# A hybrid block on eight cores: TensorE's order in the loop over segments, fill operands in its waits, rates solved in one run, and the first fold of the transitions on GpSimd

## The diff under test

TensorE applies the states before it makes the steps, and does the first reads of a turn between the maps and their sums; the rates are turned one segment later, in segments 3 and 4, and the reads follow in pairs in segments 5 to 7. From segment 2 on, each turn ends with 20 multiplications of a constant 128 x 256 bf16 operand whose result is not used, 14 more stand before the last states. The groups of the norms are (4, 2, 2) segments in place of (4, 3, 1), and the end of the layer is reordered on TensorE, ScalarE and VectorE. The solve of the rates takes both halves of the chunks in one operation, into one semaphore step. The fold of level 1 goes from VectorE, where it stood between the steps 19 to 22, to GpSimd. The memsets of QS and KS stand around the unfold. The tile E lies in LQK instead of GAM.

```diff
         MAPS_AT = 4
-        FOLD_AT = 19
-
-
-        RATES_TURNED = {2: range(0, 4), 3: range(4, 8)}
-        READ_OUT = {4: (0, 1), 5: (2, 3), 6: (4,), 7: (5,), 8: (6,)}
-        READ_AT = {(3, 7): 0, (4, 1): 1, (4, 7): 2, (5, 1): 3, (5, 7): 4, (6, 7): 5, (7, 7): 6}
+
+
+        RATES_TURNED = {3: range(0, 4), 4: range(4, 8)}
+        READ_OUT = {5: (0, 1), 6: (2, 3), 7: (4, 5), 8: (6,)}
+        READ_AT = {(4, 6): 0, (5, 0): 1, (5, 6): 2, (6, 0): 3, (6, 6): 4, (7, 0): 5, (7, 6): 6}
+        FILLED, LAST_FILLED = 20, 14
...
-        VEC_BANK, SQUARES_BANK = (3, 2), (3, 1)
+        VEC_BANK, SQUARES_BANK = (3, 0), (3, 0)
...
-            E = GAM[:].rearrange("p c t s -> p (c t s)")[:, 0:HALVES_N * P].rearrange("p (n x) -> p n x", x=P)
+            E = LQK[:].rearrange("p w d t -> p (w d t)").rearrange("p (n x) -> p n x", x=P)
...
-        NORM_GROUPS = ((0, 4), (4, 7), (7, 8))
-        GROUP_AT = (0, 0, 3)
+        NORM_GROUPS = ((0, 4), (4, 6), (6, 8))
+        GROUP_AT = (0, 0, 2)
...
-                pe.wait_ge(rates_solved, u + 1)
+                    pe.wait_ge(rates_solved, 1)
...
             for g in range(1, SEG + 1):
-                if g < SEG:
-                    steps_of_segment(g)
-                if g + 1 < SEG:
-                    maps_of_segment(g + 1)
-                    sums_of_segment(g + 1)
                 if g == 2:
                     pe.wait_ge(qw_loaded, 2 * 16 * SEG)
                     pe.wait_ge(a_read, R_MEAN)
                 if g > 1:
                     states_applied(g - 2)
+                if g < SEG:
+                    steps_of_segment(g)
+                if g + 1 < SEG:
+                    maps_of_segment(g + 1)
                 if g == SEG - 1:
                     norms(0)
+                if g == SEG:
+                    spread_rates(0)
+                    norms(1)
                 for k in RATES_TURNED.get(g, ()):
                     rates_by_token(k, g - 1)
-                for k in READ_OUT.get(g, ()):
+                for k in READ_OUT.get(g, ())[0:1]:
                     reads_of_segment(k, g - 1)
-
-            spread_rates(0)
+                if g + 1 < SEG:
+                    sums_of_segment(g + 1)
+                for k in READ_OUT.get(g, ())[1:]:
+                    reads_of_segment(k, g - 1)
+                if 1 < g < SEG:
+                    pe.wait_ge(columns_moved, g)
+                    keep_running(pe, MAP_BANK[g % 2], FILLED)
+
             bias_in(0)
             pe.wait_ge(wout_ready, 3)
             project(0)
+            keep_running(pe, SPREAD_BANK[1], LAST_FILLED)
             states_applied(SEG - 1)
+            spread_rates(1)
+            reads_of_segment(SEG - 1, SEG)
             pe.wait_ge(state_made, CHUNKS)
+            pe.wait_ge(roots_made, 2)
             pe.wait_ge(vec_squared, 1)
             vector_products(lambda rows, e: ones[rows, 0:1], 1, VS, SQUARES_BANK)
-            norms(1)
-            pe.wait_ge(a_read, R_SQUARES + 1)
+            pe.wait_ge(by_head, SEG)
+            norms(2)
+            pe.wait_ge(a_read, R_SQUARES)
             vector_products(lambda rows, e: awout[rows, 1 + e, :], P, V0, VEC_BANK)
-            reads_of_segment(SEG - 1, SEG)
-            spread_rates(1)
-            pe.wait_ge(by_head, SEG)
             bias_in(1)
-            norms(2)
             spread_rates(2)
...
-                    if g == SEG - 2:
-                        square_reads(0)
-                        roots(0)
-                if (g, c) == (SEG - 1, 2):
+                if (g, c) == (SEG - 2, 2):
+                    square_reads(0)
+                if (g, c) == (SEG - 2, 6):
+                    roots(0)
+                if (g, c) == (SEG - 1, 1):
                     wide_rates(0)
+                    square_reads(1)
+                if (g, c) == (SEG - 1, 5):
+                    roots(1)
+            states_by_head(SEG - 1)
+            wide_rates(1)
             act.wait_ge(pool_steps, 2)
             act.activation(VS, V0, ACT.Square).then_inc(vec_squared, 1)
-            states_by_head(SEG - 1)
-            square_reads(1)
+            square_reads(2)
             act.wait_ge(a_read, R_SQUARES)
             act.activation(vss[:], vss[:], ACT.Sqrt).then_inc(to_dve, 1)
-            roots(1)
+            roots(2)
+            wide_rates(2)
...
-            wide_rates(1)
             vectors_scaled(0)
             vectors_scaled(1)
-            square_reads(2)
-            roots(2)
-            wide_rates(2)
...
                 if g == 0:
-                    v.wait_ge(pool_scaled, POOL_QD)
+                    v.wait_ge(qw_loaded, 2 * 16 * SEG)
...
-            fold_ops = fold(v, link, 1)
...
-                if n == FOLD_AT:
-                    v.wait_ge(tree_in, 1)
-                if FOLD_AT <= n < FOLD_AT + 4:
-                    next(fold_ops)
-                if n == FOLD_AT + 4:
-                    v.nop().then_inc(tree_in, 1)
-                if c == 5 and g:
+                if c == 4 and g:
                     values_in(g - 1)
                 if (g, c) in READ_AT:
                     own_heads(READ_AT[g, c])
-                if (g, c) == (SEG - 1, 0):
+                if (g, c) == (SEG - 2, NC - 1):
                     rates(0)
-                if (g, c) == (SEG - 1, 6):
+                if (g, c) == (SEG - 1, 5):
                     norm_reads(0)
             states_turn(SEG - 1)
+            rates(1)
             values_in(SEG - 1)
+            norm_reads(1)
+            own_heads(SEG - 1)
             v.wait_ge(a_full, F_SQUARES)
             for half in range(HALVES):
                 ins = v.tensor_scalar(vss[:, half * SH // P:(half + 1) * SH // P],
                                       PS[:, SQUARES_BANK[half], 0:SH // P], 1.0 / D, A_EPS, ALU.mult, ALU.add)
             ins.then_inc(a_read, 1)
             add_half(0)
-            rates(1)
             ans.wait()
             v.reciprocal(rrms[:], vss[:]).then_inc(rates_made, 1)
-            own_heads(SEG - 1)
-            norm_reads(1)
+            rates(2)
             vectors_added(0)
-            rates(2)
+            norm_reads(2)
             vectors_added(1)
-            norm_reads(2)
             add_half(1)
             v.wait_ge(x_raw, NCH)
...
-        def solve_rates(eng, link, room, u, done):
-
-            cs = slice(u * HALF, (u + 1) * HALF)
+        def solve_rates(eng, link, room, done):
+
             for r in range(C - 1, 0, -1):
                 n = C - r
-                pv = room[:, u * SH:u * SH + HALF * n * r].rearrange("p (c t s) -> p c t s", c=HALF, t=n)
-                link(eng.tensor_tensor(pv, bcast(PA[:, cs, r:C, r], 3, r), bcast(LA[:, cs, r, 0:r], 2, n), ALU.mult))
-                ins = eng.tensor_tensor(PA[:, cs, r:C, 0:r], PA[:, cs, r:C, 0:r], pv, ALU.subtract)
+                pv = room[:, 0:NC * n * r].rearrange("p (c t s) -> p c t s", c=NC, t=n)
+                link(eng.tensor_tensor(pv, bcast(PA[:, :, r:C, r], 3, r), bcast(LA[:, :, r, 0:r], 2, n), ALU.mult))
+                ins = eng.tensor_tensor(PA[:, :, r:C, 0:r], PA[:, :, r:C, 0:r], pv, ALU.subtract)
...
-            for u in range(2):
-                solve_rates(pool, link, PRS, u, rates_solved)
+            solve_rates(pool, link, PRS, rates_solved)
 
 
             link(pool.memset(VI[0:PAIRS_N], 0.0))
-            pool.wait_ge(tree_in, 2)
-            for l in range(2, LEVELS + 1):
-                for _ in fold(pool, link, l):
-                    pass
+            pool.wait_ge(tree_in, 1)
+            for l in range(1, LEVELS + 1):
+                fold(pool, link, l)
             pool.tensor_copy(VE[:], TRA[LEVELS][:, :, 2, 0]).then_inc(pool_steps, 1)
+            pool.wait_ge(rates_turned, RATE_GROUPS)
+            pool.memset(QS[:].bitcast(F32), 0.0).then_inc(q_side_set, 1)
             pool.wait_ge(first_state, 16)
             for l in range(LEVELS, -1, -1):
                 unfold(pool, link, l)
-            pool.wait_ge(pool_steps, 1)
             pool.nop().then_inc(pool_steps, 1)
+            pool.memset(KS[:, 1:].bitcast(F32), PAIR_OF_MINUS_ONES).then_inc(k_side_set, 1)
             pool.wait_ge(reads_made, SEG)
-            pool.memset(QS[:].bitcast(F32), 0.0).then_inc(q_side_set, 1)
-            pool.memset(KS[:, 1:].bitcast(F32), PAIR_OF_MINUS_ONES).then_inc(k_side_set, 1)
             for g in (0, 2, 3):
                 pool.memset(VA[g][:], 1.0).then_inc(va_set, 1)
```

More of the change, by code:

```diff
@@ L1406, in norm_reads, with last_added @@
                                 ).then_inc(reads_normed, 1)
+            def last_added(c, of, ins):
+                if c == of:
+                    ins.then_inc(x_raw, 1)
+                else:
+                    link(ins)
             def vectors_added(c):
@@ L1411, in vectors_added @@
                 link(v.tensor_tensor(OT[:, tc], OT[:, tc], SQ[:, tc], ALU.mult))
-                link(v.tensor_tensor(X[:, tc], X[:, tc], OT[:, tc], ALU.add))
```

(7 more changed lines are left out.)

## The computation

```python
def step(carry, x):                      # layer 0, scanned over 1024 tokens
    vec, St = carry
    u, r, c, ca, sa, qt, kt, vt, at, bt = x
    vp = einsum('bpi,pij->bpj', vec.reshape(b, D // 2, 2), W_block)
    x1, x2 = vp[..., 0], vp[..., 1]
    rot = stack([x1 * ca - x2 * sa, x1 * sa + x2 * ca], axis=-1).reshape(b, D)
    vec_new = u * rot + r * c
    pred = einsum('bhij,bhi->bhj', St, kt)
    S_new = at * St + bt * (kt[..., :, None] * (vt - pred)[..., None, :])
    read = einsum('bhij,bhi->bhj', S_new, qt)
    return (vec_new, S_new), (vec_new, read)

m = rmsnorm(reads, rms_m_w).reshape(b, s, D)
vread = rmsnorm(vec_states, rms_v_w)
a(x) = (concatenate([m, vread], -1) @ W_out + b_out) * sigmoid(og_in)

x = x + a(layernorm(x)); x = x + ffn(layernorm(x))
x = x + b(layernorm(x)); x = x + ffn(layernorm(x))
```

## Where the time went without the edit

| | |
|---|---|
| time, median of 2 runs | 462.74 us (462.1 to 463.38) |
| the profiled execution | 459.68 us, span 457.8 us on the slowest core (453.7 to 457.8) |
| busy share of the span | TensorE 78%, VectorE 64%, ScalarE 55%, GpSimd 47% |
| chain that ended last | TensorE 42%, VectorE 21%, ScalarE 13%, GpSimd 12%, issue 8% |
| granted TensorE clock, 90 to 103 / 103 to 123 us | 0.85 / 0.50 |
| 123 to 143 / 143 to 163 / 163 to 183 / 183 to 195 us | 0.75 / 0.50 / 0.50 / 0.64 |

### Profiler output for the unedited kernel

How to read it: one execution, slowest core, us unless ns; L and a number is a source line. 1 busy time by engine, 2 the same in 40 slices (tenths; PEclk the granted TensorE clock), 3 DMA queues, 4 the chain that set the end, 5 groups by cost and what they waited for, 6 DMA issues and landing times.

```text
span 457.8 us, 8780 instructions; the slowest of 8 cores (453.7 to 457.8 us)
## 1 busy us (share of the span) xinstructions
PE 355.5 (78%) x3416; PEld 206.5 (45%) x3416; DVE 294.9 (64%) x700; ACT 249.9 (55%) x428; POOL 214.7 (47%) x322
## 2 busy tenths in 40 slices
PE   5989796864756569974799999799997787758576
PEld 2424464543534358752122222256655464634365
DVE  5989986899166552569495874557237976624644
ACT  1587754541412321367899999765444317358551
POOL 5988797899977800261885444400000220226400
PEclk9999987885676555685599999999999799659969
DMA  6111315200000000004400000000000000320000
GB/s 169 33 47 47 77 17 91 84 1 0 1 4 2 3 2 3 0 1 139 141 1 1 2 0 1 1 0 1 1 1 0 1 0 2 104 71 1 1 1 11
DMA packets 16245, 12.22 MB, mean 27 GB/s; under 512 B 2715, under 2 KB 15691, under 8 KB 16204
## 3 DMA queue, kind: packets, MB, share of 16 engines
q1 hardware_dynamic: 15450, 10.96, 9.2%
q10 hardware_dynamic: 754, 0.70, 0.6%
HBM read 3.75 MB, written 0.13 MB: 8 GB/s over the span
## 4 chain that ended last, share of the span: by engine, by line
PE 42%; DVE 21%; ACT 13%; POOL 12%; issue 8%; DMA 1%; SPq 1%; ACTq 0%; POOLq 0%; DVEq 0%
ACT PX L2376 8%; PE PS L2213 5%; POOL PAT L1482 5%; PE PS L2206 5%; POOL XL L1481 5%; PE PS L2194 3%; PE PS L2232 3%; POOL PX L2083 3%; DVE PS L1264 2%; DVE PRD L1263 2%; DVE PAIR L567 2%; PE PS L2166 2%; PE PS L797 2%; PE PS L908 2%; ACT QKS L2311 2%
## 5 line engine op out<-in xcount | busy, mean ns | idle before, releaser
L2376 ACT ACTIVATE PX<-PS 128x1024 f32<-128x1024 f32 (+3 forms) x112 | 85.5, 920 | 8.1 <-PE PS L2166 8.1
L2194 PE MATMUL PS<-PX,VA 128*32 128x512 f32 (+9 forms) x640 | 54.9, 435 | 4.1 <-POOL PX L2083 3.9
L2083 POOL TENSOR_TENSOR PX<-PX,maskf 128x256 f32<-128x256 f32 (+1 forms) x48 | 43.5, 929 | 29.0 <-ACT PX L2376 28.9
L2166 PE MATMUL PS<-QS,KS 64*128 64x512 bf16 (+9 forms) x320 | 37.6, 309 | 11.5 <-ACT PX L2376 4.4
L2166 PEld LDWEIGHTS PS<-QS,KS 64*128 64x128 bf16 x320 | 12.3, 97 | 54.6 <-ACT PX L2376 31.9
L2551 DVE RECIPROCAL DEN<-DEN 128x512 f32<-128x512 f32 (+1 forms) x12 | 33.8, 2820 | 0.4
L1872 POOL TENSOR_TENSOR TKV<-QKF,VF 128x260 f32<-128x260 f32 x1 | 1.2, 1206 | 65.9 <-DVE QKF L1815 65.9
L2206 PE MATMUL PS<-HT,fw 128*128 128x512 f32 (+1 forms) x54 | 23.7, 585 | 2.2 <-ACT HT L517 1.8
L2073 POOL TENSOR_TENSOR VA<-QKV,rrms 128x128 f32<-128x128 f32 x16 | 7.0, 474 | 36.6 <-DVE rrms L2481 36.6
L2550 DVE LOAD_MASK_SELECT DEN<-PS x12 | 0.2, 14 | 37.0 <-PE PS L2194 36.7
L2194 PEld LDWEIGHTS PS<-PX,VA 128*32 128x32 f32 x640 | 14.2, 112 | 20.3 <-POOL PX L2083 12.3
(11 more groups left out here) (383 smaller groups left out, 912.0 us busy)
## 6 DMA issues: line engine op xcount, KB each, us to landing
KS<-QP SPq DMA_DIRECT2D x24, 128.0 KB
QS<-QP SPq DMA_DIRECT2D x12, 128.0 KB
fw<-f_w SPq DMA_DIRECT2D x1, 770.0 KB, 7.3
fmid<-f_mid SPq DMA_DIRECT2D x1, 640.0 KB
X<-x SPq DMA_DIRECT2D x2, 256.0 KB, 4.7
LQK<-CY SPq DMA_DIRECT2D x8, 64.0 KB, 2.6
LQK<-SQ SPq DMA_DIRECT2D x8, 64.0 KB, 2.6
VW<-XL SPq DMA_DIRECT2D x8, 64.0 KB, 2.6
```

The lines of the kernel that those rows point to most:

```text
L2083: pool.tensor_tensor(block, block, bcast(L.mask[:], 1, 2 * halves), ALU.mult).then_inc(L.probs_masked, 1)
L2166: last = pe.matmul(PS[:, 2 * (u % DEPTH) + side, at:at + w - c0], KS[rows, pair, kt * P:(kt + 1) * P], QS[rows, pair, qc * w + c0:(qc + 1) ...
L2194: last = pe.matmul(PS[32 * h:32 * h + 32, SCORES_BANKS + it % 2, c0:w], VA[g][:, kt, h, :], px[:, i % 2, at:at + w - c0], start=(kt == 0), ...
L2376: act.activation(tile(PX[u % PDEPTH][:]), tile(PS[:, k:k + 2, :]), ACT.Exp).then_inc(L.probs_ready, 1)
```

## On the chip

Run time went down by 4.5%.

| | before | changed |
|---|---|---|
| time, median | 463.34 us (10 runs) | 449.79 us (439.03 to 453.08, 11 runs) |
| ratio, 95% interval | 1 | 0.9549, 0.9492 to 0.9606 |
| profiled execution, its span on the slowest core | 459.68, 457.8 us | 443.58, 441.7 us |
| mean span of the cores | 455.3 us | 435.6 us |
| mean granted clock, median core of each die | 0.842, 0.836 | 0.896, 0.907 |

The ratio puts the 462.74 us of the start at 441.9 us, 20.9 us less, with 439.2 to 444.5 us for its interval. The ratio and the mean spans leave out executions and dies (groups of four cores) that ran at a lower clock than the rest, while the medians hold all. The kernel before had mean spans of 455.5, 455.0 and 455.2 us on three chips, and the 455.3 us is the mean over them and the profiled execution, so this row compares kernels across chips.

What follows compares the result with a forecast made beforehand. No engine was full: a ring of waits between VectorE and TensorE, about 13 us per segment, bound the stage. Vector products 14 us sooner plus 0.5 us counted for the tail gave 462.7 - 14.5 = 448 us, range 440 to 457.

Steps and rivals of the forecast that it cites:

- TensorE's wait for the rates, 8.36 us: TensorE's stand in the second half of the rates: goes by asking one segment later and a solve ending near 104 us.
- the second reason: GpSimd's solve of the rates: half as many, larger operations, no longer beside VectorE's fold, end it near 104 us.
- VectorE's wait for the applied states: In VectorE's turns: 14.7 us in four times mostly goes, as states are applied before steps; part returns as read waits.
- A turn: One segment's round between VectorE and TensorE: shrinks from 13 to about 11 us, loop ending near 161 instead of 171.
- The start of the vector products: TensorE's products behind the loop: can start near 165 us instead of 179.13, 14 us sooner.
- The clock: TensorE, at its lower clock in most of the stage: fill operands in gaps such as 3.54 us should lift it.
- GpSimd's chain: First fold added on GpSimd, about 13.3 us from near 104 us; vector states ready near 162 instead of 158.6 us.
- the last term of the sum: Shorter tail behind the vector products: perhaps 2 to 4 us more, some of it lost to waits.
- The feared other side: Clock stays low, 4 us fills push turns over 13 us, vector states at 172 us: about 461 us; within 2%, 0.21.

## Afterwards

### Why the prediction was right in its direction and too small in its sum

The change made the kernel faster by 20.9 us (ratio 0.9549), to 441.9 us; the forecast was 14.5 us less, 448 us, in a range of 440 to 457 us. "Mean span" below is the mean over the cores from the first to the last instruction.

**The main cause.** The order of the work on TensorE and the fills brought most of the gain, and the changes on GpSimd nothing measurable. Three parts were told apart. Applying the states before the steps, with the sums behind the first reads, is worth 7.9 us: with the old order and no fills the mean span was 448.1 us, with the new order and no fills 440.2 us, on one chip. The fill operands are worth 4.6 to 4.8 us: without them the changed kernel's 435.6 us became 440.2 us, with the old order 443.3 us became 448.1 us, and put alone into the kernel before they brought it from 455.5 to 450.8 us. What is left, 455.5 - 448.1 = 7.4 us, is shared by the rates asked for one segment later and the new end of the layer. With the old order and no fills, the steps of segment 4 already began 6.1 us earlier than in the kernel before, which speaks for the later request as most of this part, but doesn't show it alone. Asking for the rates early again cost the changed kernel 4.2 us, though with the solve in one run; the end of the layer was not tried by itself.

**TensorE's wait for the rates, 8.36 us.** The forecast had it go for two reasons, the later request and an earlier solve. The wait did go, and the solve did end at 103.2 us (forecast: near 104). But the second reason was worth nothing: with the solve in two halves and the fold back on VectorE, the solve ended at 117.8 us, TensorE asked for its second half at 118.5 us (on two of eight cores it waited, 1.20 and 0.37 us), and the mean span was 435.5 us, as for the changed kernel on the same chip. Only the later request counted. The 8.36 us are not all gained either: TensorE's new order has it wait for the first states, so the steps of segment 3 begin at 104.8 us instead of 101.6, and those of segment 4 only 3.8 us earlier than before.

**VectorE's wait for the applied states.** The forecast said it mostly goes and partly returns as waits for the reads. It was 14.7 us in four times (17.1 us in five from 100 us on) and is 5.4 us; waits for the reads are 7.9 us (3.8 before). That 7.9 us of waits for the sums came in too was not forecast. A turn was forecast at 11 us. Three turns took 29.3 us, 9.8 each, against 37.8 us before.

**The start of the vector products.** The forecast of 165 us matches the mean of 165.2, but by two misses that cancel. The loop ended at 158.4 us in the mean of the cores (171.2 before), where the forecast had 161. From there to the vector products it took 6.8 us (7.6 before), where the forecast left only 4, without giving a reason. That part of the match is luck.

**The clock.** That fills lift it was forecast, but the sum had no term for it. From 116 to 145 us the clock was 1.00 on seven of eight cores; before, it was 0.78 to 0.93 from 120 to 132 us, and 0.50 on five of eight cores from 132 to 145 us. The larger part came in the last turn and behind it: without fills the stretch from the last steps to the vector products took 24.0 us instead of 19.4, and three turns 31.0 instead of 29.3.

**GpSimd's chain.** The fold was forecast at 13.3 us and took 12.6; the vector states were forecast for 162 us and were ready at 161.1. These sizes were right, and they did not decide the time: TensorE was still busy with reads and projections and started the vector products at 166.5 us on that core with no idle time before them, as on the seven others. The margin is small (ready at 161.5 us, used at 165.2, in the mean of the cores). With the rates asked for early again the vector states came at 166.6 us, and TensorE waited 0.6 to 2.4 us for them on all eight cores.

**The step that failed** is the last term of the sum. The forecast gave the shorter tail "perhaps 2 to 4 us more, some of it lost to waits", and counted 0.5 us. From the vector products to the end of the layer the cores took 18.4 us before and 14.3 us after, so 4.1 us, all of it kept. Without fills this stretch took 15.7 us, in the new order of the turn and in the old; so 2.7 us are there without fills, and 1.4 us come with them. With 13.6 us up to the vector products (forecast 14) that makes 17.7 us in the profiled executions. By mean span the kernel gained 19.7 us, since the changed kernel's profiled execution had 437.2 us and the mean is 435.6 us. Why the ratio gives 1.2 us more, 20.9 us, is not explained; on another chip two executions of the changed kernel took 18.7 us less than the kernel before.

The feared other side was a clock that stays low, with long fills and late vector states. One piece of it happened on the slowest core: its clock fell in the last turn (0.60 from 145 to 157 us), and the fill there took 4.45 us.

In the kernel before, operations of GpSimd's solve on 252 elements took 2.06 us beside VectorE's fold and 0.67 to 1.06 us elsewhere. This fits what the Trainium skill says in "SBUF — State Buffer", section "Who interferes with whom": a VectorE instruction with two SBUF inputs contends with a GpSimd instruction that reads SBUF. The trace agrees: they stretched while VectorE ran 128 x 1536 multiplications of 1.8 to 1.9 us. It did not matter here, since TensorE asked for the solve's result only when it was there, or nearly so.

### What to carry to other kernels

In a ring between two engines, look first at the order of the instructions inside a turn: issue first what the other engine waits for, and put between what only needs to be there later. A wait on a slow producer can be removed by asking later, which here made the faster producer worthless; test the two apart before keeping both. A wait that goes away is not a gain of its whole length: here 8.4 us of it left, and the next turns began 3.8 us earlier. Fill operands pay where they lie in gaps of the engine's list; they also hold whatever stands behind them, so their length has to be measured at the low clock too.

### What the runs showed of the hardware

TensorE's fill, 20 matmuls of 128 x 256 bf16, took 2.35 us at a granted clock of 1.00 and 4.45 us at 0.50, near the ratio of the two levels, 2.4 and 1.2 GHz.

A busy TensorE did not bring the clock back at once. In the kernel without fills it was busy for 13.00 of 13.00 us from 157 us on, and the clock in that whole stretch was 0.50. In the changed kernel core 0 and core 1 went through the same turn, 145 to 157 us, at 0.60 and 1.00 (length; busy time and instructions of PE, PEld, DVE, ACT, POOL; clock; DMA share, GB/s):

```profile
145.00:157.00 12.00, 11.10 (x230) 8.51 (x230) 7.80 (x28) 4.08 (x10) 10.90 (x28) 0.60 0.01 4
...
145.00:157.00 12.00, 9.23 (x301) 7.84 (x302) 9.07 (x32) 4.34 (x10) 10.63 (x33) 1.00 0.01 4
```

The core with more busy time had the lower clock, as its instructions are longer at that clock; on it the clock had fallen during the small products of the norms, 128 x 16, behind the steps:

```profile
147.03 0.38 PE L877 MATMUL PS<-SSQ,ident 128*128 128x16 f32 x2
...
147.58 0.59 PE L877 MATMUL PS<-SSQ,ident 128*128 128x16 f32 x2
```

The Trainium skill, in "TensorE: Matmul & The Clock Gate", section "What's actually happening", has activity release the lower clock. The trace agrees with that for the fills, and the 13.00 us at 0.50 show that the busy column alone doesn't tell what the clock will be.
